# Fourth pair's tiles loaded in parts between the third one's rows, pair sums ahead of contractions, fifth pair's store ahead of the fourth's rows

## The diff under test

In the third pair (p = 2), SyncE loads the fourth pair's eight tiles as two, three and three instead of four and four, with the rows of each half between them, and it stores the fifth pair's embeddings before it copies its share of the fourth pair's layer-1 rows. For the second halves of the first three pairs SyncE copies all of the layer-2 rows and ScalarE none. At the start six instead of four tiles of the first half are loaded ahead of the second half's store. On TensorE the first block of a pair's sums moves ahead of the last layer-1 contraction, behind a wait for its product; at the start, sums and layer 0 of the second half each move ahead of one contraction; in the third pair the fourth's second block of sums moves ahead of all layer-2 contractions and its layer 0 ahead of all but one, and the fifth pair's first sums move up by one. On VectorE the three reductions ahead of the fourth pair's products move in between them.

```diff
--- before.py
+++ after.py
@@ -268,7 +268,7 @@
                 sp.wait_ge(relued[1] if c else relued1_half, p + 1)
                 if p >= 2:
                     sp.wait_ge(prod_ready, first2(p - 2) + TS)
-                replicate(sp, yrep2[p % 2], y[1], yrep2_half[c], (1,), c)
+                replicate(sp, yrep2[p % 2], y[1], yrep2_half[c], range(SS) if c else (1,), c)
 
             def load_during(i, n):
 
@@ -302,10 +302,10 @@
             sp.dma_start(w0_diag_sb[:], w0_diag).then_inc(w0_in, 16)
             sp.dma_start(back_sb[:], back).then_inc(w0_in, 16)
             store_half(0, 0)
-            load_half(0, 0, range(TS // 2))
+            load_half(0, 0, range(TS - 2))
 
             store_half(0, 1)
-            load_half(0, 0, range(TS // 2, TS))
+            load_half(0, 0, range(TS - 2, TS))
             load_half(0, 1)
             for c in range(2):
                 store_half(1, c)
@@ -321,15 +321,18 @@
             sp.wait_ge(yrep2_half[1], REPLICATED * 2)
             load_xrep(2, 0, 0, lambda t: first2(0) + TS)
             store_x(3, 0)
-            load_xrep(3, 0, 1, lambda t: first2(1) + TS, range(TS // 2))
-            for c in range(2):
-                half_rows2(2, c)
+
+            load_xrep(3, 0, 1, lambda t: first2(1) + TS, range(0, 2))
+            half_rows2(2, 0)
+            sp.wait_ge(yrep2_half[0], REPLICATED * 3)
+            load_xrep(3, 0, 1, lambda t: first2(1) + TS, range(2, 5))
+            half_rows2(2, 1)
             sp.wait_ge(yrep2_half[1], REPLICATED * 3)
-            load_xrep(3, 0, 1, lambda t: first2(1) + TS, range(TS // 2, TS))
+            load_xrep(3, 0, 1, lambda t: first2(1) + TS, range(5, TS))
+            store_x(0, 1)
             sp.wait_ge(relued[0], HALVED + 1)
             replicate(sp, yrep1[1], y[0], yrep1_in[1], (1,))
             sp.wait_ge(yrep1_in[1], REPLICATED)
-            store_x(0, 1)
 
             load_xrep(0, 1, 0, lambda t: first2(2) + TS // 2 + t // 2 + 1)
             store_x(1, 1)
@@ -420,10 +423,12 @@
                 at = 2 * CCOLS * c
                 nc.scalar.activation(y[1][:, at:at + 2 * CCOLS], acc[1][:, at:at + 2 * CCOLS],
                                      ACT.Relu).then_inc(relued[1] if c else relued1_half, 1)
-                act.wait_ge(relued[1] if c else relued1_half, p + 1)
+                if c:
+                    return
+                act.wait_ge(relued1_half, p + 1)
                 if p >= 2:
                     act.wait_ge(prod_ready, first2(p - 2) + TS)
-                replicate(act, yrep2[p % 2], y[1], yrep2_half[c], (0,), c)
+                replicate(act, yrep2[p % 2], y[1], yrep2_half[0], (0,), 0)
 
             def relu1(i, n):
                 p, _, _, par, half = pair(i, n)
@@ -607,10 +612,7 @@
                 half_layer1(p, 1, {0: ((2, 0),)} if p == 1 else {} if p else {1: ((0, 0),)})
                 half_layer2(p, 0, {} if p + 1 == HALVED else {2: ((1, p),)})
                 half_layer2(p, 1, {})
-
-            for m, of in ((2, 1), (1, 2), (0, 3)):
-                reduce_d(m, of)
-            layer1(0, 3, {4: ((2, 2),)})
+            layer1(0, 3, {1: ((2, 1),), 3: ((1, 2), (0, 3)), 5: ((2, 2),)})
             layer1(0, 4, {1: ((1, 3),), 2: ((0, 4),)})
 
             def both_layers(i, n):
@@ -880,31 +882,44 @@
             spread_first()
             warm_up(WARM_ON)
             pe.wait_ge(w12_in, 32)
+            first_sums(1)
             half_layer1(0, 0, 0)
-            first_sums(1)
+            first_layer0(1)
             half_layer1(0, 0, 1)
-            first_layer0(1)
             spread(0, (1,))
             half_layer1(0, 0, 2)
             half_layer1(0, 0, 3)
             for p in range(HALVED):
                 for c in range(0 if p else 1, 2):
+                    for u in range(TS // 2 - c):
+                        half_layer1(p, c, u)
+
+                pe.wait_ge(prod_ready, first1(p) + TS)
+                pair_sums(0, p + 1, 0)
+                half_layer1(p, 1, TS // 2 - 1)
+                if p + 1 < HALVED:
+                    half_layer2(p, 0, 0)
+                    half_layer2(p, 0, 1)
+                    pair_sums(0, p + 1, 1)
+                    half_layer2(p, 0, 2)
+                    for k in range(SUMS + 1):
+                        layer0(0, p + 1, k)
+                    half_layer2(p, 0, 3)
+                    spread(p + 1)
                     for u in range(TS // 2):
-                        half_layer1(p, c, u)
-                pair_sums(0, p + 1, 0)
-                half_layer2(p, 0, 0)
-                half_layer2(p, 0, 1)
-                pair_sums(0, p + 1, 1)
-                half_layer2(p, 0, 2)
-                for k in range(SUMS + 1):
-                    layer0(0, p + 1, k)
-                half_layer2(p, 0, 3)
-                if p + 1 < SPREAD:
-                    spread(p + 1)
-                for u in range(TS // 2):
-                    if p + 1 == HALVED and u == TS // 2 - 2:
-                        pair_sums(0, HALVED + 1, 0)
-                    half_layer2(p, 1, u)
+                        half_layer2(p, 1, u)
+                else:
+
+                    pair_sums(0, p + 1, 1)
+                    half_layer2(p, 0, 0)
+                    for k in range(SUMS + 1):
+                        layer0(0, p + 1, k)
+                    for u in range(1, TS // 2):
+                        half_layer2(p, 0, u)
+                    half_layer2(p, 1, 0)
+                    pair_sums(0, p + 2, 0)
+                    for u in range(1, TS // 2):
+                        half_layer2(p, 1, u)
             pair_sums(0, HALVED + 1, 1)
             layer1(0, HALVED, {}, {0: (0, 1, 2, 3, 4)})
             sums_at = {0: (0,), 2: (1,)}
```

## What the kernel has to compute

```python
def _L0_rec_ref(embeddings, W0, W1, W2):
    x0 = embeddings                      # (1024, 32, 16)
    xk = x0
    outs = []
    for W in (W0, W1, W2):               # (32,32,64), (32,64,64), (32,64,64)
        xk = jax.nn.relu(jnp.einsum('bmd,bhd,mhk->bkd', x0, xk, W))
        outs.append(jnp.sum(xk, axis=2))
    return jnp.concatenate(outs, axis=1)
...
e = jnp.stack([tbl_0[ids[:, 0]], ..., tbl_31[ids[:, 31]]], axis=1)
z = _L0_rec_ref(e, L0_rec_W0, L0_rec_W1, L0_rec_W2)
h = jnp.concatenate([z, dense_ctx], axis=1)
h = jnp.maximum(h @ W_top1 + b_top1, 0.0)
h = jnp.maximum(h @ W_top2 + b_top2, 0.0)
y = h @ W_top3
```

## The kernel as it stood

| what | value |
|---|---|
| median of 3 runs | 649.12 us (646.33 to 668.55) |
| profiled execution, its own time | 647.92 us |
| span of the profiled execution | 645.9 us |
| VectorE busy | 596.7 us (92%) |
| TensorE matmul busy | 616.9 us (96%), clock 0.99 to 1.00 of full speed in every stretch read |
| GpSimd busy (gathers) | 444.1 us (69%) |
| VectorE, one product of a full tile | 2.28 us, 207 of them, 11.3 us idle ahead of them |
| VectorE, one product of halves | 2.28 us, 48 of them, 15.6 us idle ahead of them |
| ScalarE, one square of 128x512 | 0.603 us, 120 of them |
| chain that ended last | PE 67%, DVE 14%, issue 7%, DMA 6% |

### Its profile

One profiled execution on the slowest core, in us unless ns is written; L12 is line 12 of the kernel. 1 busy time (PEld: TensorE's weight loads), 2 busy tenths in 40 slices (PEclk: granted clock), 3 DMA queues, 4 the chain that ended last, 5 costly groups with the idle time before them and its releaser, 6 DMA issues.

```text
span 645.9 us, 9765 instructions
## 1 busy us (share of the span) xinstructions
PE 616.9 (96%) x3787; PEld 263.2 (41%) x3788; DVE 596.7 (92%) x315; ACT 117.5 (18%) x252; POOL 444.1 (69%) x262
## 2 busy tenths in 40 slices
PE   6889999999699999999999999999999999999997
PEld 3455556554234333443334333343334433342424
DVE  1399999979699999999999999999999999999993
ACT  0203030221111303021021302112031211110101
POOL 6778787888888888888888888888888840000000
PEclk9999999999899999999999999999999999999999
DMA  6557455667529084572919257380937538190200
GB/s 192 150 173 224 119 148 202 187 181 249 172 66 336 9 244 170 144 263 71 315 30 310 95 161 250 82 322 12 303 101 224 184 94 311 34 345 24 65 14 0
DMA packets 60883, 106.18 MB, mean 164 GB/s; under 512 B 16049, under 2 KB 28193, under 8 KB 60850
## 3 DMA queue, kind: packets, MB, share of 16 engines
q1 hardware_dynamic: 34466, 72.96, 32.6%
q10 hardware_dynamic: 18192, 30.65, 16.5%
q0 software_dynamic: 8192, 2.11, 2.9%
HBM read 72.42 MB, written 2.10 MB: 115 GB/s over the span
## 4 chain that ended last, share of the span: by engine, by line
PE 67%; DVE 14%; issue 7%; DMA 6%; POOL 2%; ACTq 2%; SPq 1%; ACT 1%; DVEq 0%
PE banks L771 40%; DVE prod L531 10%; PE banks L672 8%; PE banks L744 7%; PE banks L653 4%; DMA yrep<-y 4%; DVE prod L543 3%; POOL emb L221 2%; ACTq L192 2%; PE banks L682 2%; PE banks L790 2%; PE banks L782 2%; DVE zt L569 1%; SPq L259 1%; DMA xrep<-x_scratch 1%
## 5 line engine op out<-in xcount | busy, mean ns | idle before, releaser
L221 POOL DMA_INDIRECT emb<-in_table,rows_sb x256 | 443.1, 1731 | 78.0 <-issue 77.4
L531 DVE TENSOR_TENSOR prod<-xrep,yrep 128x2048 f32<-128x2048 f32 x207 | 460.1, 2283 | 11.3 <-DMA yrep<-y 8.5
L771 PE MATMUL banks<-prod,w_sb 128*64 128x512 f32 x1664 | 379.8, 597 | 12.0 <-DVE prod L531 11.3
L771 PEld LDWEIGHTS banks<-prod,w_sb 128*64 128x64 f32 x1664 | 116.1, 137 | 238.2 <-issue 203.6
L744 PE MATMUL banks<-prod,w_sb 128*64 128x256 f32 x768 | 88.6, 382 | 4.6 <-DVE prod L543 3.0
L375 ACT ACTIVATE squares<-banks 128x512 f32<-128x512 f32 x120 | 62.0, 603 | 78.0 <-PE banks L653 74.4
L744 PEld LDWEIGHTS banks<-prod,w_sb 128*64 128x64 f32 x768 | 53.2, 137 | 37.9 <-DVE prod L543 6.1
L543 DVE TENSOR_TENSOR prod<-xrep,banks 128x2048 f32<-128x2048 f32 x24 | 53.4, 2281 | 14.7 <-PE banks L719 9.7
L672 PE MATMUL banks<-squares,w_sb 128*64 128x512 f32 (+1 forms) x272 | 64.1, 572 | 1.5 <-ACT squares L388 1.5
L543 DVE TENSOR_TENSOR prod<-xrep,yrep 128x2048 f32<-128x2048 f32 x24 | 53.4, 2285 | 0.9 <-DMA yrep<-y 0.8
L653 PE MATMUL banks<-emb,pick_sb 32*128 32x256 f32 (+1 forms) x544 | 36.7, 386 | 1.3 <-DMA emb<-in_table,rows_sb 1.3
(11 more groups left out here) (45 smaller groups left out, 96.3 us busy)
## 6 DMA issues: line engine op xcount, KB each, us to landing
xrep<-x_scratch SPq DMA_DIRECT2D x112, 512.0 KB, 7.1
yrep<-y ACTq DMA_DIRECT2D x102, 256.0 KB
xrep<-x_scratch SPq DMA_DIRECT2D x32, 256.0 KB, 4.8
emb<-in_table,rows_sb POOLq DMA_INDIRECT x256, 6.8
x_scratch<-emb SPq DMA_DIRECT2D x52, 32.0 KB
yrep<-y ACTq DMA_DIRECT2D x12, 128.0 KB
yrep<-y SPq DMA_DIRECT2D x12, 128.0 KB
w_sb<-in_w ACTq DMA_DIRECT2D x2, 512.0 KB, 5.6
```

The costliest lines, as they stand in the source:

```text
L221: nc.gpsimd.indirect_dma_start(emb[slot][:, j * DIM:j * DIM + DIM], None, table, bass.IndirectOffsetOnAxis(ap=rows_sb[:, JS * p + j:JS * p ...
L531: nc.vector.tensor_tensor(prod[t % RING][:], xr[:, t:t + 1, :].to_broadcast([P, SS, COLS]), yr[:], ALU.mult).then_inc(prod_ready, 1)
L771: mm = nc.tensor.matmul(to[UNITS * c:UNITS * c + UNITS, :], w[:, t, s, :], prod[t % RING][:, s, HALF * c:HALF * c + HALF], start=(t == 0 a ...
```

## Forecast, written ahead of the run

The prediction took VectorE to bound the kernel from the fifth pair on; wins of 0 + 0.5 + 4 = 4.5 us were to bring it from 649.1 to 644.6 us, 8 times in 10 within 639 to 650 us.

## Measured

Slower: a run takes 2.0% more time than it did.

The changed kernel takes 662.17 us (median of 6 runs, 658.85 to 666.76) beside 650.29 us for the kernel before in the same series; the ratio is 1.0204, with a 95% interval of 1.0145 to 1.0263. The profiled execution took 666.76 us, its span is 665.0 us (before: 645.9). It is the slowest of the six, so the two spans lie 19.1 us apart where the two medians lie 11.9 us apart. Of 57 executions of the kernel before in all series here seven lie above 655 us (656.47 to 669.21) and the others between 645.71 and 653.86 us; the ratios compare the undisturbed ones.

What follows compares the result with a forecast made beforehand.

Steps and rivals of the forecast that it cites:

- VectorE bounds the kernel from the fifth pair on: From the fifth pair: VectorE busy 130.46 of 132 us (168 to 300 us), so earlier wins reach the end unchanged.
- At the start gain and loss cancel: Start: earlier tiles' gain cancels against first sums waiting for the second pair's gather and SyncE issuing row copies alone: 0.
- 1.7 us had been counted: Start: tiles 4 and 5 coming ahead of the store are worth about 1.7 us.
- In the third pair layer 0 can move up by 1.5 us from 129.90 us: Third pair: the fourth's layer 0 moves up only 1.5 us, as its squares follow the last layer-1 contraction on ScalarE.
- the 2.5 us forecast: Third pair: TensorE stands still for about 2.5 us meanwhile.
- the ring then stalls: Third pair: with a ring of four, the second half's products wait for contractions behind layer 0.
- the forecast start of the fourth pair's products, 141.5 us: Fourth pair: products start near 141.5 instead of 143.86 us but owe 1.86 us of reductions; about 0.5 us won.
- In the fifth pair, with the early store, the rows land before VectorE is free: Fifth pair: tile loads start near 142 us, not 148.98; less 0.9 us of ring stall, about 4 us won.
- All the wins together: Whole kernel: 0 at the start, 0.5 us in the fourth pair and 4 us in the fifth sum to 4.5 us.
- The way in which it was said to end slower: First three pairs: second-half rows 1 to 2 us late each, third pair's ring stall reaching 4 us: about 651 us.

Runs made afterwards that it cites:

- the late part alone: Kernel before plus fourth pair's split tiles, earlier fifth-pair store, fourth's sums and layer 0 moved up, three reductions between products: 647.2 us, ratio 0.9978.

## Review

### Why the prediction was wrong

The main cause, outright: beside a row of nine VectorE products that read two SBUF tiles, one gather of GpSimd took 20.11 us instead of 2.5, and the next two 6.89 and 4.69 us. The seventh pair's gathers ended 27.3 us later than in the kernel before (216.31 against 188.98 us), its sums waited 8.15 us on TensorE, VectorE 8.97 us behind them, and from then on the chain that ended last ran mostly through the gathers (GpSimd has 51% of it, 2% before). With every second gather left out from the fifth pair on, the changed kernel took 645.9 us and the kernel before 648.49 us; with small writes of VectorE between the products, nothing left out, the changed kernel took 644.71 us; and the kernel before with one gather held back, and no part of the change, took 669.15 us.

Not all of the 27.3 us is the long gathers. When the first of them began, GpSimd was already 4.4 us late (the pair's eighth gather started at 172.70 us, before at 168.27 us): in the kernel before four gathers between 163.28 and 168 us took 0.94 or 0.95 us each beside VectorE's wait of 4.91 us, and without that wait they take 1.89 to 2.50 us. This lateness alone costs nothing: with the small writes the pair's gathers ended at 195.96 us, 7 us later than before, and the kernel was faster.

The sum of the 19.1 us between the two spans (665.0 - 645.9), by VectorE's timeline: 2.76 us won up to the row of nine products; 8.97 us lost in the first wait; 1.02 us in the wait right behind it; 10.1 us in waits for TensorE between 230 and 620 us (11.8 us after, 1.7 before); the other 1.8 us in smaller differences. Up to 1.5 us of the first wait is TensorE's clock: right after it had stood still for 8.15 us, two groups of sixteen matmuls took 2.09 and 4.21 us where they took 1.15 and 3.65 us before, and the clock granted between 218 and 224 us was 0.73 of full speed on average (part of the stretch at the lower level, 1.2 of 2.4 GHz).

Point by point:

- VectorE bounds the kernel from the fifth pair on, so time won before should reach the end unchanged: this is the step that failed. VectorE was busy for 130.46 of 132 us between 168 and 300 us in the kernel before, and that was read as if nothing else were near. But GpSimd gathered without a break in the same stretch: 56 gathers of 114.86 us together and 0.3 us between two make 131.7 of the 132 us. Beside products about one gather goes through with each, and a pair has sixteen of both: in the kernel before sixteen gathers to 302.08 us took 37.0 us, and sixteen products to 298.98 us, with the reductions between them, 37.0 us too. So GpSimd can't make up much of what it is late. In the kernel before the seventh pair's gathers had ended by 188.98 us and its sums ran at 212.67 us, 23.7 us later. The sums would come 2.8 us earlier now, and 1.7 us pass between the end of the last gather and the sums (216.31 and 218.00 us), which leaves 19.2 us to spare; a lateness of 27.3 us was 8.1 us more than that, the wait of 8.15 us. A bound by VectorE holds only as long as the engine with that slack is not held up. The forecast had no term for it at all. Where gathers can't be late, the step holds: with small writes between the products the lead at the end was kept.
- At the start gain and loss cancel: nearly. The tile loads ahead of the store brought waits of 2.56 us for tiles and 0.55 us for TensorE instead of one of 3.87 us, 0.8 us won where 1.7 us had been counted. The first pair's second-half rows were ready 2 us later (the rectification at 49.15 and not 47.19 us, behind the moved sums) and SyncE issued all four copies in 2.51 us: a new wait of 1.71 us. The second pair's products started 0.7 us later than before.
- In the third pair layer 0 can move up by 1.5 us from 129.90 us: it did not, it started at 130.22 us. The block of sums ahead of it started 1.2 us earlier (125.88 and not 127.05 us), after TensorE had stood still for 2.44 us, about the 2.5 us forecast. But the sums then took 2.09 us where they took 1.15 us before, and the contraction behind them 2.48 and not 1.95 us; the clock granted between 125 and 130 us was 0.66 of full speed on average (before, 1.00 between 120 and 131 us). The forecast had put no term for the clock. That the ring then stalls was right: the waits for it were 1.27 and 3.66 us, 4.9 us together, where the forecast start of the fourth pair's products, 141.5 us, leaves about 4 us. They started at 143.07 us.
- In the fifth pair, with the early store, the rows land before VectorE is free: right, and in size too. The tile loads were issued from 142.81 us instead of 148.98 us, the wait of 4.91 us is gone, and a stall of 1.12 us for TensorE came instead: 3.8 us won, where about 4 us had been forecast.
- All the wins together were forecast at 4.5 us; 2.76 us were measured in the trace, and 2.6 us between the two kernels with half the gathers. The 1.7 us that are missing are, but for 0.2 us, the late start of the fourth pair's products (143.07 and not 141.5 us).
- The way in which it was said to end slower, late row copies and a longer ring stall with 651 us, is not what happened. Those costs are in the trace, and they are inside the 2.76 us that were won in spite of them.

How GpSimd is held up shows in the starts and ends. In the ordinary state beside products a gather ends 0.90 us after the start of the next product and takes 1.90 us. In the ten traces 31 gathers are longer than 3.1 us. Twenty-one of them ended about 0.90 us after the start of a reduction; nine got in between two products where the second started late, 2.25 to 3.05 us after the first and not 2.20 us; one, of 4.69 us in the changed kernel, got in between two products 2.20 us apart. So there are two states beside the same instructions, one in which GpSimd gets in at each product and one in which it waits, all but once, for a reduction or for a break of about 0.05 us or more. The Trainium skill, in "SBUF — State Buffer", section "SBUF: two separate sides", says that VectorE and GpSimd share a pair of ports under an exclusive lock, that the other engine fully blocks while it is held, and that for a VectorE instruction with two SBUF inputs this holds against a GpSimd operation that reads SBUF. The gathers, which take their row numbers from the SBUF tile `rows_sb`, agree with it: 1.90 us beside products with both inputs in SBUF, 0.94 us beside products with one of them in PSUM. A further sentence of the same page, in "A bandwidth-pool intuition that's wrong (but worth ruling out)", has the blocked transfer go on some 115 ns after the end of the VectorE instruction; here the 20.11 us gather passed the ends of eight products before it went on, so in this state the measurement differs from the page, and the measurement decides.

What starts the second state is not settled. It does not need the change: the kernel before with half the gathers had twelve such gathers in its trace. They cost it nothing, since its gathers had time to spare. Of the ten gathers in these runs that began after GpSimd had been idle for more than 1 us, eight were longer than 3.1 us. It does not need the loss of VectorE's breaks: with the early part of the change alone (the order at the start, a pair's first sums ahead of its last layer-1 contraction, and SyncE copying all second-half rows) both breaks (3.59 and 4.63 us) were there, and the execution of 662.84 us had the same 20.11 us gather. It is not one part of the change: the early part alone had two of 12 executions above 655 us, the late part alone three of 10, the whole change all ten of ten, and the kernel before seven of 57. Whether all of these executions had long gathers is not shown, as only three of them were profiled (two of the whole change, one of the early part); those three had them. And it needs little to miss it: writes of one number per partition, eight at a time and all behind a reduction, brought the changed kernel to 647.38 us in ten executions, none above 648.96. In their trace the gather beside the first of the nine products started 0.50 us into it and not 0.60 us. That may point to the exact position of gathers against products, but gathers that started 0.61 us into the first of the nine products got through in 2.49 us in the kernel before (175.47 against 174.86 us) and with the late part alone (174.90 against 174.29 us), so position to 0.01 us does not decide alone.

### What to carry to other kernels

A VectorE that is busy all the time is not the only limit: look for the engine that runs without a break beside it, count its slack where its result is used (here about 20 us for GpSimd's gathers), and ask what could hold it up by that much. Where GpSimd issues gathers beside long rows of VectorE instructions with two SBUF inputs, look for single gathers that are several times the usual length; three gathers of 31.7 us together in 256 hardly show in a mean (1861 ns against 1731). A small VectorE write between such instructions cost nearly nothing here and turned a loss of 2% into a gain of 0.5%; whether it does so elsewhere has to be measured over many executions, since times above 655 us come now and then (seven of 57 in the kernel before), and a single profile can show either kind.

### What the runs showed of the hardware

The length of a gather goes with where VectorE's operands lie. In the kernel before, one beside products whose rows lie in PSUM, and one beside products with both inputs in SBUF:

```profile
109.58 0.94 POOL L221 DMA_INDIRECT emb<-in_table,rows_sb  x1 [0.30 <-issue]
...
126.23 1.90 POOL L221 DMA_INDIRECT emb<-in_table,rows_sb  x1 [0.30 <-issue]
```

The Trainium skill, in "GPSIMD Engine Reference", section "8. Key points", says that GpSimd contends with VectorE instructions that have two SBUF inputs, or that run in one of its faster modes with two ports. This trace agrees, 0.94 against 1.90 us.

Not expected: that one gather can wait through nine products in a row, the same to 0.01 us in different executions (20.11, 20.10 and 20.11 us, then 6.89, 6.90 and 6.89, then 4.69 three times); that a delay of 0.05 us in VectorE's row lets it in; that a gather which begins after GpSimd has been idle is often a long one (14.67 us with half the gathers, 11.56 us with one gather held back); and that 32 writes of about 0.06 us each go with 17 us of the kernel's time (664.17 against 647.38 us).
